# Moving the output-bias addition of a language-model tower from GpSimd to VectorE, tile by tile

### What is the reference?

```python
h = tok(x, ...)                                    # (16, 512, 512)
h = h + attn(layernorm(h), Wq, bq, Wk, bk, Wv, bv, Wout, bout)
h = h + ffn(layernorm(h), ln_gamma, ln_beta, ...)

# the end of attn: 16 heads of 32
attn = einsum('bhqk,bhkd->bhqd', softmax(scores), v)
return attn.transpose(0, 2, 1, 3).reshape(b, s, 512) @ Wout.T + bout
```

### What was edited?

VectorE adds the bias to tile j just before it waits for output product j; it waits first for the reload of all four tiles. GpSimd no longer waits for the reload nor adds. The final addition waits for the bias of its own tile instead of all four.

```diff
                 elif name[:3] == "OUT":
+                    dve.wait_ge(back_in, 64 * (n + 1))
+                    vec.tensor_tensor(back_h[:, j, :], back_h[:, j, :], bout[:, :], ALU.add).then_inc(bout_added, 1)
                     dve.wait_ge(out_mm, R * n + j + 1)
-                    dve.wait_ge(bout_added, R * n + R)
+                    dve.wait_ge(bout_added, R * n + j + 1)
                     vec.tensor_tensor(back_h[:, j, :], bank, back_h[:, j, :], ALU.add).then_inc(h2_ready, 1)
                     dve.wait_ge(h2_ready, R * n + j + 1)
                     vec.bn_stats(stats2[:, j, :], back_h[:, j, :]).then_inc(ln2_stats, 1)
...
-                    if t == RELOAD_SLOT + 1 and present(b):
-                        pool.wait_ge(back_in, 64 * (b + 1))
-                        for r in range(R):
-                            gp.tensor_tensor(back_h[:, r, :], back_h[:, r, :], bout[:, :], ALU.add).then_inc(bout_added, 1)
```

### What does the profiler show before the change?

How to read it: one execution, slowest core, us unless ns; L and a number is a source line. 1 busy time by engine, 2 the same in 40 slices (tenths; PEclk the granted TensorE clock), 3 DMA queues, 4 the chain that set the end, 5 groups by cost and what they waited for, 6 DMA issues and landing times. The chain is left out here.

```text
span 2016.7 us, 29367 instructions
## 1 busy us (share of the span) xinstructions
PE 1802.8 (89%) x8044; PEld 1114.2 (55%) x8044; DVE 1579.4 (78%) x3451; ACT 1602.4 (79%) x4085; POOL 726.8 (36%) x1164
## 2 busy tenths in 40 slices
PE   3899999999999999999999999999999999976381
PEld 2656555555555565655555655656555655532271
DVE  5465797978888887979797878888796977775696
ACT  3589898989888898989898988888897988872254
POOL 2010434333343434243433324342424323334367
PEclk7989999999999999999999999999999999987655
DMA  4425252524344342525252434435251524321243
GB/s 153 113 64 132 52 136 64 135 77 123 98 106 111 90 128 73 148 51 140 57 135 77 121 94 105 118 79 139 59 137 56 135 65 109 82 53 47 96 95 77
DMA packets 125940, 198.12 MB, mean 98 GB/s; under 512 B 40464, under 2 KB 44496, under 8 KB 121680
## 3 DMA queue, kind: packets, MB, share of 16 engines
q1 hardware_dynamic: 117968, 191.87, 36.0%
q0 software_dynamic: 7808, 4.36, 1.6%
HBM read 53.86 MB, written 40.53 MB: 47 GB/s over the span
## 5 line engine op out<-in xcount | busy, mean ns | idle before, releaser
L1228 DVE TENSOR_REDUCE minus_max<-ps_m 128x1 f32<-128x512 f32 x1024 | 684.1, 683 | 201.3 <-PE ps_m L737 198.9
L924 ACT ACTIVATE ps_m<-ps_m,minus_max 128x512 f32<-128x512 f32 x1024 | 684.6, 670 | 64.5 <-DVE minus_max L1228 62.2
L963 ACT ACTIVATE prob<-ps_t 128x512 f32<-128x512 f32 x1024 | 583.4, 598 | 126.2 <-PE ps_t L753 121.2
L737 PE MATMUL ps_m<-k_stack,q_stack 96*128 96x512 f32 x1024 | 441.8, 455 | 23.1 <-ACT ps_m L924 20.0
L753 PE MATMUL ps_t<-q_stack,k_stack 98*128 98x512 f32 x1024 | 436.9, 462 | 25.1 <-DMA q_stack<-shift_t 17.3
L753 PEld LDWEIGHTS ps_t<-q_stack,k_stack 98*128 98x128 f32 x1024 | 191.8, 191 | 176.7 <-issue 71.8
L737 PEld LDWEIGHTS ps_m<-k_stack,q_stack 96*128 96x128 f32 x1024 | 190.7, 190 | 172.3 <-ACT ps_m L924 80.7
L768 PE MATMUL ps_v<-prob,v 128*32 128x512 f32 x2048 | 262.8, 616 | 0.6 <-ACT prob L963 0.6
L714 PE MATMUL ps_u<-wo,attn_t 128*128 128x512 f32 x512 | 254.5, 597 | 2.7 <-DVE attn_t L1132 2.7
L924 ACT ACTIVATION_READ_ACCUMULATOR ps_m<-ps_m,minus_max 128x1 f32 x1024 | 217.8, 213 | 0.0
L1449 POOL TENSOR_TENSOR sign<-sign,slope_sign 128x512 bf16<-128x512 bf16 x64 | 74.5, 1164 | 366.2 <-ACT sign L934 365.7
(11 more groups left out here) (195 smaller groups left out, 3146.7 us busy)
## 6 DMA issues: line engine op xcount, KB each, us to landing
out_h<-back_h SPq DMA_DIRECT2D x88, 256.0 KB, 2.5
q_stack<-qk_hi SPq DMA_DIRECT2D x256, 64.0 KB, 2.0
q_stack<-qk_lo SPq DMA_DIRECT2D x256, 64.0 KB, 2.0
q_stack<-q_stack SPq DMA_DIRECT2D x64, 256.0 KB, 3.0
k_stack<-qk_hi SPq DMA_DIRECT2D x256, 64.0 KB, 2.0
k_stack<-qk_lo SPq DMA_DIRECT2D x256, 64.0 KB, 2.0
k_stack<-k_stack SPq DMA_DIRECT2D x64, 256.0 KB, 3.1
recip<-recip_rows SPq DMA_DIRECT2D x256, 64.0 KB, 2.2
```

What stands on the lines that cost most here:

```text
L737: mm(bank, q_stack[0:SCORE_ROWS, sg, i, qt * P:(qt + 1) * P], k_stack[0:SCORE_ROWS, sg, i, :], start=True, stop=True).then_inc(max_mm, 1)
L924: a(bank, bank, ACT.Exp, bias=minus_max[:, g % 2, s:s + 1], accum_out=exp_sum[:, g % 2, s:s + 1]).then_inc(exp_sum_ready, 1)
L963: a(prob[:, t % 2, i, :], ps_t[:, i % 2, :], ACT.Exp).then_inc(prob_ready, 1)
L1228: vec.tensor_reduce(minus_max[:, mg % 2, k:k + 1], stream_bank(step), X_AXIS, ALU.max, negate=True).then_inc(max_ready, 1)
```

### What were the times without the change?

| | |
|---|---|
| time, median of 3 (us) | 2016.08 (2015.61 to 2019.05) |
| profiled execution (us) | 2018.53, span 2016.7 |
| busy, share of the span | PE 89%, ACT 79%, DVE 78%, POOL 36% |
| `back_h + bout` on GpSimd | 64 times, 80.2 us |
| mean granted TensorE clock | 0.94 of full speed |

### Faster or slower?

The edit cost 0.53% of the run time.

The kernel took 2025.88 us (median of 8 runs, 2020.02 to 2031.16) against 2015.61 us before: ratio 1.0053, 95% interval [1.0036, 1.0069]. It is slower by half a per cent, about 10 us (7 to 14 us by the interval), where 2018.8 us and no change that counts had been forecast; the range of 2012 to 2028 us holds it.

What follows compares the result with a forecast made beforehand. The prediction took TensorE to set the pace in the first slots of each batch. It summed 3.8 us in 15 batches + 0.7 - 1.8 us in the last to 2.7 us more, so 2018.8 us, range 2012 to 2028 us.

Steps and rivals of the forecast that it cites:

- TensorE sets the pace in these slots, and the additions lie between the row maxima: First slots of each of 16 batches: VectorE's maxima wait 10.3 us per middle batch for TensorE; output additions lie between them.
- The new work is 64 additions of 0.69 us, 2.76 us a batch: VectorE, all batches: 64 additions of two SBUF tiles at 689 ns each, about 44 us of new work.
- GpSimd's additions are on no path in the earlier batches: Middle batch: GpSimd's four additions end before the first output addition asks for them.
- VectorE's 10.3 us of waiting per batch absorb the additions but for 0.25 us: Middle batches: most delay vanishes in VectorE's waits; an estimated 0.25 us a batch reaches TensorE, 3.8 us in 15 batches.
- The rival that a whole addition per batch reaches TensorE, about 2026 us: Through the score banks, 0.7 us by 15, with the last batch about 2026 us; chance of slower 0.38.
- the central case: Whole kernel: 2.7 us more, 2018.8 us, no change that counts; chance of within 0.2% 0.47.
- The last batch gains 1.8 us from GpSimd and loses 0.7 us to one addition: Last batch: without GpSimd's additions some 1.8 us come back; three new additions fit into waits, one costs 0.7 us.
- the prediction's other rival, 2012 us by stretching in other batches: Other batches: nothing reaches TensorE and GpSimd's stretching of VectorE operations recurs there, 2012 us; chance of faster 0.15.

### Why the prediction fell short by one step

The main cause: of VectorE's four new additions per batch, one, that of the last tile, costs its whole duration. A batch is cut into 16 slots, timed here from the first score product of one to that of the next, and this addition stands in slot 4. There it comes ahead of the output addition and of three row maxima, whose exponentials free the score banks that TensorE waits for. TensorE's weight load behind that chain waited 0.19 us before the change and 0.83 to 0.88 us after it, and the slot grew from 7.18 to 7.87 us in each of 15 batches: 10.4 us, beside a measured loss of about 10 us. The traces also show 2.5 us more in slot 3 and 1.0 us less at the end of the last batch; the sum of some 12 us lies inside the 7 to 14 us of the measured interval. With that one addition moved to a place where VectorE waits for TensorE, all 64 still on VectorE, the kernel took 2012.7 us against 2016.35 us before (ratio 0.9990, interval 0.9972 to 1.0008); with that one alone on VectorE and the other three on GpSimd it took 2024.61 us (1.0032, 1.0017 to 1.0048).

- *TensorE sets the pace in these slots, and the additions lie between the row maxima.* Right. It is why a delay of VectorE counts only where TensorE already waits, through ScalarE, for a maximum.
- *The new work is 64 additions of 0.69 us, 2.76 us a batch.* Right: 681 ns each.
- *GpSimd's additions are on no path in the earlier batches.* Right: in a middle batch the last of them ended at 1082.8 us and the first output addition started at 1088.3 us, and with no bias added by any engine, slots 3 and 4 kept their lengths, and the time came out at 2013.56 us (0.9993, 0.9975 to 1.0010).
- *VectorE's 10.3 us of waiting per batch absorb the additions but for 0.25 us.* This step failed; the 0.25 us was an estimate that no row gave. Measured were 0.69 us in slot 4 and about 0.15 us in slot 3, 0.84 us together. The 10.3 us was a sum over the batch, and its size was not what mattered. A wait absorbs a delay only if it lies behind the delayed work and ahead of the next operation that TensorE needs. In slot 4 VectorE's wait of 1.30 us lay ahead of the addition; behind it three maxima stood queued, and the next idle time came after the first exponential that TensorE waited for. A row of the trace before showed this place: the weight load waiting 0.19 us for the exponential.
- *The rival that a whole addition per batch reaches TensorE, about 2026 us.* This is what happened, by the score banks that it named, and for one addition of the four. It deserved more weight than the central case. It did not say which addition, and left out slot 3, so that its figure came within 1 us of the measured 2025.88 us is in part luck.
- *The last batch gains 1.8 us from GpSimd and loses 0.7 us to one addition.* Right in the sum, not in both terms. The last attention product did start 1.7 us earlier. But counted from the last score product, the last operation of the routing came 2.3 us earlier with no bias added at all (74.91 against 77.20 us) and 1.0 us earlier with the additions on VectorE (76.18 us), so 1.3 us were taken back; with the last tile's addition moved forward it was 74.89 us, so all of that is this one addition. Both terms were 0.5 to 0.6 us too small, and that their difference of 1.1 us was nearly met is luck. TensorE's clock had a part in the gain: in the last output products the granted clock was 0.50 until 12.3 us after the last score product in the kernel before and until 8.9 us in the kernel after, then 1.00; the first output addition started 2.6 us earlier (10.80 against 13.39 us).

The other three additions show the contrast. The first is followed by a wait of VectorE for TensorE, of 1.02 us before the change and 0.22 us after it; slots 1 and 2 did not change by more than 0.01 us in the mean. The 0.15 us of slot 3 were there with the three first additions on VectorE and without the last, and absent with the last alone. With only the last tile's bias back on GpSimd they stayed in slot 3, and the time was 2013.43 us (0.9984, 0.9966 to 1.0002): 15 x 0.15 = 2.3 us do not rise above the run-to-run spread. Which wait in slot 3 passes them on was not followed.

On the stretched operations at the end of the last batch: three of VectorE's operations of 0.20, 0.28 and 0.22 us took 0.88, 1.22 and 1.18 us while GpSimd added, and were at 0.20, 0.28 and 0.22 us without it. Each of the three ended 0.05 to 0.08 us after one of GpSimd's additions did. VectorE's reductions in the same stretch kept their 0.16 us, and in the 15 earlier batches nothing was stretched, since only row maxima, reciprocals and attention products ran beside GpSimd's additions there, none of which reads two SBUF tensors (one operation that does met an addition for 0.03 us and kept its 0.22 us). So the prediction's other rival, 2012 us by stretching in other batches, had nothing to gain there. The Trainium skill ("SBUF — State Buffer", section "Who interferes with whom") states that a VectorE instruction with two SBUF inputs contends with a GpSimd instruction that reads SBUF, and that a reduction never does on this chip. The traces agree for both: 1.22 us against 0.28, and 0.16 us throughout. The operation of 0.88 us reads one SBUF tensor and constants; the same section of the Trainium skill lists its kind (`tensor_scalar`) among those that can contend, in modes that use both ports. Whether it ran in one, no row shows.

Open: from the last score product to the end the traces of the six kernels (before, after and four variants) took 180.8 to 187.7 us, and of the 5.4 us between before and after 4.4 us lie in GpSimd's scattered writes of the final stage, which the change does not touch. From the first of these writes to the end it was 91.4 us before and 87.0 us after, but about 91.4 us also with no bias added at all. So a gain of 1 or 2 us at the end of the last batch is seen in the trace but not in the times, and why the writes vary was not tried.

### What carries over to other kernels?

Idle time of an engine is slack only behind the work that is added, and only up to the next result that the pacing engine waits for. Look for the first wait of the pacing engine for a result that depends on the added work: where it was above zero here, with no idle time of VectorE in between, 0.69 us of added work passed through whole. Where several small operations can go anywhere between two events, put them where the engine waits for the pacing engine, not next to their consumer. Work taken off an engine with idle time gains nothing by itself: 80 us taken off GpSimd showed no gain in the time.

### What did the runs show of the hardware?

In the middle of the span TensorE's clock fell after a wait at the boundary of two batches, where the first score product waits for a transfer. After the change this happened in four batches of 15, before it in two; it costs 1.6 us each time (slot 0 takes 7.97 us in place of 6.37) and is part of the spread of the times. The timeline of TensorE after the change, at one such boundary:

```profile
1307.05 0.50 PE L753 MATMUL ps_t<-q_stack,k_stack 98*128 98x512 f32 x1 [1.73 <-DMA q_stack<-shift_t]
...
1308.09 0.40 PE L663 MATMUL ps_u<-wv_hi,z_t_hi 128*128 128x512 f32 x1
1308.32 0.40 PE L663 MATMUL ps_u<-wv_hi,z_t_lo 128*128 128x512 f32 x1
...
1309.33 0.63 PE L663 MATMUL ps_u<-wv_hi,z_t_lo 128*128 128x512 f32 x1
1309.75 0.63 PE L663 MATMUL ps_u<-wv_lo,z_t_hi 128*128 128x512 f32 x1
```

and its granted clock (the last column but two) in three stretches:

```profile
1307.10:1308.50 1.40, 1.40 (x6) 1.18 (x7) 0.68 (x2) 0.60 (x1) 0.00 (x0) 1.00 0.00 0
1308.50:1312.20 3.70, 3.70 (x11) 2.85 (x11) 1.30 (x4) 1.93 (x5) 0.00 (x0) 0.54 0.01 2
1312.20:1315.10 2.90, 2.90 (x13) 1.74 (x11) 1.66 (x3) 2.37 (x7) 0.00 (x0) 1.00 0.04 4
```

Products of the same size start 0.23 us apart at full clock and 0.43 us apart, 1.8 times as far, in the middle stretch, where the granted clock is 0.54, near half of full speed. The Trainium skill ("TensorE: Matmul & The Clock Gate", section "What's actually happening") states that the clock has two levels, 1.2 and 2.4 GHz; the granted clocks of 1.00 and near half agree. The six waits ahead of these falls were 1.68 to 2.46 us in the two traces; one of 1.69 us was followed by none.
